# A transformer block on eight cores: W1 and W3 cast by their loads, their sums moved to VectorE in bf16

**Profile.** The page is one execution under the profiler, slowest core; times in us unless marked ns, Lnnn a source line. Parts: engine busy times, 40 slices in busy tenths (PEclk is TensorE's granted clock), DMA queues, the critical chain, the costliest instruction groups (busy, mean ns, idle before and its releaser), DMA issues.

```text
span 3269.6 us, 41698 instructions; the slowest of 8 cores (3237.7 to 3269.6 us)
## 1 busy us (share of the span) xinstructions
PE 3149.0 (96%) x14592; PEld 1417.7 (43%) x14592; DVE 1402.7 (43%) x1770; ACT 839.8 (26%) x1201; POOL 956.4 (29%) x609
## 2 busy tenths in 40 slices
PE   7999999999999999999988989999899999999999
PEld 3544444444444444444433434444344444444444
DVE  2537253555555554566666676675111110111111
ACT  2544012444344444333333333332000000000000
POOL 3120223554636464444443443443000000000000
PEclk9999999999999999999999999999999999999999
DMA  8765526989877787567767667664999979887861
GB/s 285 249 210 181 177 81 148 210 201 207 198 192 198 206 193 207 181 193 211 227 201 216 187 197 244 203 221 133 300 320 286 296 277 287 252 256 244 262 226 69
DMA packets 316473, 705.92 MB, mean 216 GB/s; under 512 B 76784, under 2 KB 205808, under 8 KB 278640
## 3 DMA queue, kind: packets, MB, share of 16 engines
q1 hardware_dynamic: 189664, 513.95, 50.9%
q10 hardware_dynamic: 103424, 138.43, 12.3%
q0 software_dynamic: 23184, 50.87, 10.1%
HBM read 525.44 MB, written 197.13 MB: 221 GB/s over the span
## 4 chain that ended last, share of the span: by engine, by line
PE 84%; DMA 6%; DVE 4%; SPq 2%; issue 2%; ACT 1%; ACTq 0%; POOL 0%; DVEq 0%; POOLq 0%
PE ps L1202 40%; PE ps L1229 28%; PE ps L1053 7%; PE ps L1021 6%; PE ps L1157 3%; DMA s_ws<-wsb 3%; SPq L401 2%; DMA raw<-w 1%; DMA wof<-wo 1%; DVE wsb L606 1%; DVE wsb L608 1%; DVE wsb L604 1%; DVE wsb L601 1%; DMA wvf<-wvb_ 0%; DMA t1b<-s_t 0%
## 5 line engine op out<-in xcount | busy, mean ns | idle before, releaser
L1202 PE MATMUL ps<-xq,wset 128*128 128x512 bf16 x7168 | 1649.3, 382 | 21.9 <-DVE sil L703 9.4
L1202 PEld LDWEIGHTS ps<-xq,wset 128*128 128x128 bf16 x7168 | 703.9, 98 | 881.9 <-issue 52.0
L1229 PE MATMUL ps<-db,da 128*128 128x512 bf16 x4480 | 969.9, 380 | 16.4 <-DMA db<-s_ws 16.3
L1229 PEld LDWEIGHTS ps<-db,da 128*128 128x128 bf16 x4480 | 438.6, 98 | 547.6 <-issue 21.3
L484 POOL TENSOR_TENSOR wset<-raw 128x1024 bf16<-128x1024 f32 x128 | 304.6, 2389 | 884.7 <-PE ps L1202 643.0
L779 DVE TENSOR_TENSOR acc<-acc,ps 128x1024 f32<-128x1024 f32 x96 | 113.4, 1218 | 870.8 <-PE ps L1229 806.3
L498 POOL TENSOR_TENSOR wset<-raw 128x1024 bf16<-128x1024 f32 x128 | 313.0, 2467 | 3.8 <-PE ps L1202 3.2
L1021 PE MATMUL ps<-wob,wvb 128*128 128x512 bf16 x1024 | 230.9, 385 | 23.8 <-POOL wob L441 15.8
L952 ACT ACTIVATE wsb<-ps 128x512 bf16<-128x512 f32 x256 | 149.6, 597 | 282.5 <-PE ps L1157 167.9
L941 ACT ACTIVATE t1ev<-ps 128x512 bf16<-128x512 f32 x256 | 152.2, 595 | 270.1 <-PE ps L1157 270.0
L553 POOL DMA_DIRECT2D acc<-x x32 | 16.8, 530 | 540.4 <-DMA out<-acc 359.2
(11 more groups left out here) (75 smaller groups left out, 1913.5 us busy)
## 6 DMA issues: line engine op xcount, KB each, us to landing
db<-s_ws SPq DMA_DIRECT2D x70, 2048.0 KB, 14.0
raw<-w SPq DMA_DIRECT2D x128, 1024.0 KB, 9.3
s_hs<-hid SPq DMA_DIRECT2D x64, 896.0 KB, 6.4
s_ws<-wsb ACTq DMA_DIRECT2D x64, 896.0 KB, 6.5
da<-s_hs SPq DMA_DIRECT2D x56, 1024.0 KB, 10.1
w2b<-w POOLq DMA_DIRECT2D x128, 256.0 KB, 6.6
s_t<-t1ev ACTq DMA_DIRECT2D x128, 256.0 KB, 5.9
t1b<-s_t SPq DMA_DIRECT2D x128, 256.0 KB, 4.9
```

Source lines behind the costliest of these rows:

```text
L1202: mm = eng.matmul(bank(ubank(u, pos)), wset[m][:, (i - 1) * 1024 + d * 128:(i - 1) * 1024 + (d + 1) * 128], xq[:, XBLK[i] * 8192 + d * 102 ...
L1229: mm = eng.matmul(ps[:, PAIR[tt] * 1024 + c * 512:PAIR[tt] * 1024 + (c + 1) * 512], da[slot][:, kk * 512 + tt * 128:kk * 512 + (tt + 1) * ...
```

**Timings so far.**

- time, median of 3 runs: 3278.62 us (3276.38 to 3842.16)
- profiled execution, its own time: 3271.16 us
- its span (slowest core; all cores 3237.7 to 3269.6): 3269.6 us
- busy: PE, DVE, POOL, ACT: 3149.0, 1402.7, 956.4, 839.8 us
- granted clock of TensorE, mean by core: 0.988 to 0.992
- weight sums on GpSimd (L484, L491, L498): 304.6 + 172.3 + 313.0 us
- weight casts on ScalarE (L893): 131.4 us
- raw loads: 128 of 1024 KB, 9.3 us to landing

**Computes.**

```python
xn = layernorm(x)                                    # x [8, 2048, 2048]
q, k = xn @ Wq.T, xn @ Wk.T                          # rank 64, the same for all heads
attn = softmax(q @ k.T)                              # one 2048 x 2048 matrix per batch element
a = (attn @ (xn @ Wv.T)) @ Wo.T
h = fwht(silu(xn @ W1.T) * (xn @ W3.T))              # W1, W3 [8192, 2048]; Hadamard over 8192
x + a + h @ W2.T                                     # W2 [2048, 8192]
```

**Change tried.** The loads of W1 and W3 now go through GpSimd's queue and cast f32 to bf16 on the way, one load per set, 4096 elements a row, into four bf16 buffers, two pairs ahead. TensorE reads the two plain blocks (3 and 4) straight from raw; VectorE forms the other five from bf16, three instructions a set, in the units u % 4 == 3 (set 0 of the next pair) and u % 4 == 0 (set 1), ahead of the sums due at these places. The raw loads leave SyncE's queue, the casts leave ScalarE. In a quad of the second transform the four folds come in another order, with the wait for the old store at the third eviction rather than the first; the loads of t1b follow the new order, two of the first quad buffers swap their places in SBUF, the first group of the last stage is loaded at the unit before last, and one load of wv stands ahead of the first load of x.

```diff
-    raw = at("raw", 112, 3 * 2048, F32)
+    raw = [at(f"raw{i}", kb, 4 * 1024, BF16) for i, kb in enumerate((112, 120, 128, 172))]
-    wset = [at("wset0", 152, 7 * 1024, BF16), at("wset1", 166, 7 * 1024, BF16)]
+    wset = [at("wset0", 152, 5 * 1024, BF16), at("wset1", 162, 5 * 1024, BF16)]
...
-    da = [at(f"da{i}", kb, 8 * 512, BF16) for i, kb in enumerate((112, 196, 0, 24, 48, 72))]
-    db = [at(f"db{i}", kb, 8 * 1024, BF16) for i, kb in enumerate((120, 204, 8, 32, 56, 80))]
+    da = [at(f"da{i}", kb, 8 * 512, BF16) for i, kb in enumerate((196, 112, 0, 24, 48, 72))]
+    db = [at(f"db{i}", kb, 8 * 1024, BF16) for i, kb in enumerate((204, 120, 8, 32, 56, 80))]
...
+            load_wv(0)
             load_x(0)
-            load_wv(0)
...
-                    eng.wait_ge(fold_full, 256 + 2 * (n - 3) + 2)
+                    eng.wait_ge(fold_full, 256 + 4 * ((n - 3) // 2) + 3 + (n - 3) % 2)
...
@@ GpSimd: sums_12, sums_5, sums_67 and their schedule go; the loads come
+            def load_raw(n):
+                if n == 0:
+                    eng.wait_ge(wv_cast, 28)
+                    eng.wait_ge(s1_full, full(("wvo", 1, 3)))
+                if n == 3:
                     eng.wait_ge(as_done, 5 * 8)
                     for b in range(2):
                         eng.wait_ge(a_out[b], 32 * 4)
...
+                if n >= 4:
+                    eng.wait_ge(up_full, up(last_unit((n - 4) // 2 + 1, n % 2), 4))
+                eng.dma_start(out=raw[n % 4][:], in_=(w1, w3)[n % 2][n // 2]).then_inc(raw_in[n % 4], 16)
...
+                n = 2 * (u // 4 + 2) + u % 2
+                if u % 4 >= 2 and n < 2 * NP:
+                    load_raw(n)
@@ VectorE
+            def w_sums(s, part):
+                p, m = divmod(s, 2)
+                v, o = blocks(raw[s % 4], 1024), blocks(wset[m], 1024)
+                if p >= 1:
+                    eng.wait_ge(up_full, up(last_unit(p, m), (2, 3, 6)[part]))
+                if part == 0:
+                    eng.wait_ge(raw_in[s % 4], 16 * (s // 4 + 1))
+                    eng.tensor_tensor(out=o[:, 0:2, :], in0=v[:, 0:3:2, :],
+                                      in1=v[:, 3:4, :].to_broadcast([128, 2, 1024]), op=ALU.add).then_inc(wsum, 1)
+                if part == 1:
+                    eng.tensor_tensor(out=o[:, 2, :], in0=v[:, 0, :], in1=v[:, 1, :], op=ALU.add).then_inc(wsum, 1)
+                if part == 2:
+                    eng.tensor_tensor(out=o[:, 3:5, :], in0=v[:, 2:4, :], in1=v[:, 0:2, :],
+                                      op=ALU.subtract).then_inc(wsum, 1)
+
             def due(u, pos):
                 nonlocal summed
+                if u % 4 == 3 and u + 1 < NU:
+                    w_sums(2 * (u // 4 + 1), pos // 2)
+                if u % 4 == 0 and 4 <= u < NU:
+                    w_sums(2 * (u // 4) + 1, pos // 2)
...
+            for s in range(2):
+                for part in range(3):
+                    w_sums(s, part)
             for u in range(NU):
                 (linear if u % 2 else gate)(u)
@@ ScalarE: cast_raw and its calls go
...
                     if j == 0 and n >= 2:
                         eng.wait_ge(fsum, 4 * (n - 1))
+                    if j == 2 and n >= 2:
                         eng.wait_ge(ws_out[n % 2], 16 * (n // 2))
...
-                    eng.activation(out=blocks(wsb)[:, base + (1, 0, 2, 8)[j], :], in_=src, func=AF.Copy,
+                    eng.activation(out=blocks(wsb)[:, base + (0, 8, 1, 2)[j], :], in_=src, func=AF.Copy,
...
-                    row, right = ((0, 0), (0, 1), (1, 1), (1, 0))[j]
+                    row, right = ((0, 1), (1, 0), (0, 0), (1, 1))[j]
...
+                lhs, c = (raw[s % 4], WRAW[i]) if i in WRAW else (wset[m], WSUM[i])
```

More of the change, by code:

```diff
@@ L29 @@
 XBLK = {2: 0, 3: 1, 4: 2, 5: 3, 1: 4, 6: 5, 7: 6}
+WRAW = {3: 0, 4: 3}
+WSUM = {1: 0, 2: 1, 5: 2, 6: 3, 7: 4}
 ABLK = {1: 5, 2: 4, 3: 0, 4: 1, 5: 6, 6: 2, 7: 3}
@@ L120, in build_program @@
     wvb_ = nc.dram_tensor("wvb_", [DT - 4, 128, DT * 128], F32, kind="ExternalInput").ap()
-    w1 = nc.dram_tensor("w1", [2 * NP, 128, 2048], F32, kind="ExternalInput").ap()
-    w3 = nc.dram_tensor("w3", [2 * NP, 128, 2048], F32, kind="ExternalInput").ap()
+    w1 = nc.dram_tensor("w1", [NP, 128, 4096], F32, kind="ExternalInput").ap()
+    w3 = nc.dram_tensor("w3", [NP, 128, 4096], F32, kind="ExternalInput").ap()
     w2 = nc.dram_tensor("w2", [2 * HT, 128, 1024], F32, kind="ExternalInput").ap()
@@ L160, in build_program @@
     xs_done = sem("xs_done")
-    raw_in = [sem(f"raw_in{i}") for i in range(3)]
-    wsum, wcast = sem("wsum"), sem("wcast")
+    raw_in = [sem(f"raw_in{i}") for i in range(4)]
+    wsum = sem("wsum")
     up_full, rcopy, comb, silu_done, hsum = (
@@ L344, in _ @@
                 load_wv(n)
[L346 to L354, removed]
             def load_t1(n):
@@ L377, in load_group @@
                 if n == 0:
-                    eng.wait_ge(wsum, 12 * NP)
-                    eng.wait_ge(wcast, 4 * NP)
                     for b in range(2):
@@ L382, in load_group @@
                         eng.wait_ge(u_out[b], 16 * 8)
+                        eng.wait_ge(ws_out[b], 16 * NP)
                 if n == 1:
-                    for b in range(2):
-                        eng.wait_ge(ws_out[b], 16 * NP)
+                    eng.wait_ge(up_full, up(NU - 2, 6))
                 if n == 2:
@@ L404, in load_group @@
                 eng.dma_start(out=db[slot][:], in_=s_ws[BBLK[m], :, g * 8:(g + 1) * 8, :]).then_inc(db_in[slot], 16)
-            for n in range(3):
-                load_raw(n)
             for u in range(NU):
-                if u % 2 == 0 and u >= 2:
-                    store_hid(u // 2 - 1)
+                if u == NU - 2:
+                    load_group(0)
                 if u == F2_UNITS[0] - 1:
@@ L413, in _ @@
                         load_t1(n)
[L416 to L429, removed]
+                for pos in range(7):
+                    if pos == 2 and u % 2 == 0 and u >= 2:
+                        store_hid(u // 2 - 1)
+                    for f in fold_at[u][pos]:
+                        n = 2 * ((f - 256) // 4) + f % 4 + 1
+                        if f >= 256 and f % 4 >= 2 and n < 2 * HT:
+                            load_t1(n)
+                if u == NU - 1:
+                    load_group(1)
             store_hid(2 * NP - 1)
@@ L509, in load_w2 @@
                 eng.dma_start(out=cols(w2b, n % 8, 1024), in_=w2[n]).then_inc(w2_in[n % 8], 16)
[L512 to L520, removed]
+            for n in range(4):
+                load_raw(n)
             n1 = 0
             for u in range(NU):
[L523 to L527, removed]
                 for f in folds(u + 2):
@@ L762, in linear @@
                                   op=ALU.add).then_inc(hsum, 1)
+            eng.wait_ge(s1_full, full(("sc", TT - 1)))
+            for b in range(2):
+                eng.wait_ge(a_out[b], 32 * 4)
+            for s in range(2):
+                for part in range(3):
+                    w_sums(s, part)
             for u in range(NU):
@@ L884, in _ @@
             evict_wvo(1, 3)
[L886 to L894, removed]
             for i in range(TT):
@@ L899, in _ @@
                     store_u(1, i // 2 - 1)
[L900 to L910, removed]
             store_u(1, 7)
@@ L981, in _ @@
                 copy_r3(u)
-                p = u // 4
-                if u % 4 == 0 and 1 <= p:
-                    cast_raw(p, 1, 1)
                 fold_evicts(u, 1)
@@ L991, in _ @@
                     fold_evicts(u, pos)
-                if u % 4 == 2 and p + 1 < NP:
-                    cast_raw(p + 1, 0, 0)
-                    cast_raw(p + 1, 0, 1)
-                if u % 4 == 3 and p + 1 < NP:
-                    cast_raw(p + 1, 1, 0)
             store_ws(2 * NP - 1)
@@ L1163, in product @@
                     if pos in (0, 2):
-                        eng.wait_ge(wsum, 6 * s + 2 + m)
+                        eng.wait_ge(wsum, 3 * s + 1)
                     if pos in (1, 4):
-                        eng.wait_ge(wcast, 2 * s + 2)
+                        eng.wait_ge(raw_in[s % 4], 16 * (s // 4 + 1))
                     if pos == 3:
-                        eng.wait_ge(wsum, 6 * s + 4)
+                        eng.wait_ge(wsum, 3 * s + 2)
                     if pos >= 5:
-                        eng.wait_ge(wsum, 6 * s + 6)
+                        eng.wait_ge(wsum, 3 * s + 3)
                 if u == 0 and pos == 0:
@@ L1200, in product @@
                 i = POS[pos]
+                lhs, c = (raw[s % 4], WRAW[i]) if i in WRAW else (wset[m], WSUM[i])
                 for d in range(8):
                     mm = eng.matmul(bank(ubank(u, pos)),
-                                    wset[m][:, (i - 1) * 1024 + d * 128:(i - 1) * 1024 + (d + 1) * 128],
+                                    lhs[:, c * 1024 + d * 128:c * 1024 + (d + 1) * 128],
```

(4 more changed lines are left out.)

**Effect.** The changed kernel took 3244.66 us in the median against 3278.62 us, 34 us less.

A forecast was written before the change was run, and what follows sets the result against it. TensorE was taken to bound the kernel: some 71 us less over the second half, four fifths kept, 57 us, with about 5 us lost at the start and some 5 back at the end; 3278.6 - 57 gives about 3221 us, range 3178 to 3268.

The forecast's parts named there:

- a gain that the forecast had put at nothing: Second half: fewer bytes read from HBM and loads issued units ahead were called off the path, with no gain counted.
- The second transform: Second half of the gated up-projection: matmuls at 218 ns instead of 234, some 71 us less, four fifths kept, 57 us.
- the chain: Second transform: GpSimd stretches VectorE's sums, wsb stores land late (101.5 us ScalarE wait), evictions hold fold matmuls 43.3 us.
- the wait for loads: Weight loads, now issued units ahead: waiting for them was put off the path, with no term in us.
- The granted clock: From 1200 to 2100 us, mostly the second transform: 0.98 named beside the 234 ns matmuls, with no term of its own.
- The new order of the quads: Quads of the second transform: a quad waits for its old store only at its third eviction; no separate size.
- The seam before the last stage: At the last stage's loads: some 5 us may come back.
- The start: Before the first unit: the first weight sums, now behind VectorE's other work, cost about 5 us.
- VectorE's new work: Weight sums on VectorE: about 3.4 us per set, in two of every four units of about 14 us, off the path.
- The rival: First half: casting loads cost DMA engines twice their time, 45 us longer, about 3350 us; slower by over 2%: 0.07.
- late weights that eat the gain: Behind a DMA-bound first half: weights arriving late would eat the second half's gain, giving about 3350 us in all.

**Why the prediction was right, and where its steps were not.**

The forecast was 3221 us (range 3178 to 3268), a change of less than 2% as the likeliest case; measured were 3244.66 us and a ratio of 0.9873, 34 to 42 us gained where 57 were forecast.

**The main cause** of the gain is the end of GpSimd's weight sums. With them alone cut to a sixty-fourth, in all pairs of weight sets but the first, the kernel before ran at 0.9854 (0.981 to 0.9897) of its time; the whole change gave 0.9873. Beside a GpSimd sum, VectorE's operations with both inputs in SBUF wait for its end: one of the 128x512 bf16 sums of a quad took 1038 ns on average (the two others 846 and 821) and takes 419 ns now, while an operation with one input in PSUM took 690 ns and takes 688. The Trainium skill states this under "SBUF — State Buffer", section "Who interferes with whom": a VectorE instruction with two SBUF inputs contends with a GpSimd instruction that reads SBUF. The trace agrees, by 1038 to 419 ns in the one kind and 690 to 688 ns in the other.

That the whole change gained no more than this is a sum of parts that cancel. In medians of the cores, each step taken in one order only, moving the loads and casting them on the way gave some 32 us more in the second transform, and about as much was lost again: 15 us there by the new order of the folds, 15 at the seam before the last stage, 4 at the start. So it is in part luck that the time fell inside the range: a gain that the forecast had put at nothing stood against losses, two of which it had put as gains.

**The second transform: size near, path half wrong.** The gain of the half that holds it was put at 57 us; in the transform it was 54.4 us on the slowest cores (861.3 to 806.9), 42 us in the median of the cores (845.6 to 803.7). The forecast read the chain as: stretched sums make late stores, late stores hold ScalarE's evictions, those hold the folds. Only part of it is so. With the sums short and all else as before, the waits of the products went from 16.7 us to none and the second transform came to 820 us, yet the wait for evictions stayed at 31 us of 37. What keeps the stores late is the weight loads: without them, sums and casts cut too, the wait is 0 and the second transform 777 us, and 2% of the stores take over 10 us to land instead of 37%; with the same bytes issued from GpSimd's queue the wait is 8 us and the transform 804 us. The forecast had called the wait for loads off the path; TensorE waits for no load there, but the loads delay what it waits for. The granted clock, which the forecast named and gave no term of its own, is a part of the gain too: 0.97 to 0.98 before, 0.99 to 1.00 after, 1.00 without loads. The casts that left ScalarE gave nothing (841 us without them against 846).

**The new order of the quads was counted as a gain and shows none.** The later wait for the old store was to help. With the old order put back the changed kernel ran at 0.983 in place of 0.9873 (the intervals overlap), its second transform at 789 us in place of 804. The order frees every other slot of t1b three folds before its next use instead of five, and TensorE waits 18.8 us for t1b (21.5 us on the slowest core). On the kernel before the order alone gave 1.0005: 18 us less of the wait for evictions, 27 us more of the wait for t1b.

**The seam before the last stage was mis-sized, and by its sign.** Some 5 us were to come back at the last stage's loads; the gap between the last product and the first matmul of the last stage grew from 2.3 to 17.0 us. The first two group buffers of the last stage (da and db) have changed places; the first now lies where the quads are, so its load waits for the store of the last quad, and ScalarE issued that only behind all units. Issued right behind the last fold, the kernel ran at 0.9769 (0.9742 to 0.9797) of the time before. Some 5 us gained were forecast and 15 us lost were measured: these 20 us are about what the whole gain fell short of its 57 us.

**The start was right.** The first weight sums, now behind VectorE's other work, were put at 5 us; TensorE waits 5.8 us for them.

**VectorE's new work was right.** It was put at 3.4 us a set, within its slack; the three sums take 1.22 + 0.68 + 1.22 = 3.12 us, TensorE waits for them only at the start, and VectorE as a whole is less busy than before (1313.0 us against 1402.7).

**The rival didn't come.** Cast loads were to saturate the DMA engines and lengthen the first half by 45 us. The DMA share did rise, from 0.78 to 0.91 between 900 and 1200 us, but the 838 us from the first product to the second transform became 833. The 3350 us given for this rival don't follow from its own terms either: 45 us on 3278.6 make 3324, and late weights that eat the gain add nothing to that.

**The account of the second transform**, in medians: 846 us before; 820 with the sums away; 821 with the casts away too; 804 with the loads in GpSimd's queue; 789 as changed but for the order; 777 with no loads. What of the step from 804 to 789 is due to the bf16 bytes, what to one load per set two pairs ahead, wasn't separated, nor in the step before it the queue from the moment of issue.

**What to carry to other kernels.**

A busy engine off the path can cost by what it locks and what it has in flight: look for one operation whose duration has two values (0.42 and 2.57 us here), and ask which engine is at work in the long cases. A wait names its last link only: before the chain is believed, cut each link by itself; here the link that looked weakest, loads that TensorE never waited for, held 44 us. When buffers change places, follow who must have let go of the new place, down to where in its engine's program that store is issued.

**What was not expected of the hardware.**

Moving 128 loads of 1 MB from SyncE's queue to GpSimd's, bytes unchanged, took the second transform from 821 to 804 us and the wait for the evictions from 30.9 to 8.1 us. The Trainium skill, "DMA: Bandwidth & Descriptors", section "Issuing engines are not separate DMA queues", says that DMAs run on the same 16 DMA engines whichever engine starts them, and that spreading them saves only the time to issue them. The fewer waits don't speak against that: the moment at which each load is issued moved with the queue, and the stores that are waited for landed no sooner in the median (6.7 to 7.9 us by core with SyncE's queue, 6.9 to 7.3 with GpSimd's). How the move spares the waits stays open.

A 128x512 sum on VectorE, 0.42 us alone, could take 2.58 us, longer than the 128x1024 sum of GpSimd that it ran beside (2.36 us): it began 0.06 us behind that sum and ended 0.28 us after it. So it waited for a whole instruction of the other engine and wasn't slowed in proportion.
